# Graph network on one core: the 0/1 pick tiles are built in every pooling stage instead of once and stored

### What is the reference?

```
def _pool_max(h, edge_src, edge_dst):
    pooled = segment_max(h[edge_src], edge_dst, num_segments=N)
    return where((cnt > 0)[:, None], pooled, 0)

h1 = relu(embeddings @ Wp1.T + bp1)
p1 = _pool_max(h1, edge_src, edge_dst)
x  = relu(concatenate([embeddings, p1], axis=1) @ Wm1.T + bm1)
p2 = _pool_max(x, edge_src, edge_dst)
y2 = relu(concatenate([x, p2], axis=1) @ Wm2.T + bm2)
x  = layernorm(y2 + x, ln2_g, ln2_b)
p3 = _pool_max(x, edge_src, edge_dst)
y3 = relu(concatenate([x, p3], axis=1) @ Wm3.T + bm3)
x  = layernorm(y3 + x, ln3_g, ln3_b)
```

### What was edited?

The tensor that held the picks, its stores and their semaphores go. In all three stages the loads take the row of numbers, ScalarE subtracts, VectorE compares, and TensorE waits for VectorE's comparison in place of the load.

```
             def load_picks(n):
                 l, s = divmod(n, NT)
                 if n >= O_SLOTS:
                     sp.wait_ge(picks_used, used_by(n - O_SLOTS))
-                    if n - O_SLOTS < NT:
-                        sp.wait_ge(picks_out[n % O_SLOTS], 16 * ((n - O_SLOTS) // O_SLOTS + 1))
-                if l:
-                    sp.wait_ge(picks_out[s % O_SLOTS], 16 * (s // O_SLOTS + 1))
-                    picks = O[s * P:(s + 1) * P, :]
-                else:
-                    picks = IDX[POOL_OF[s]:POOL_OF[s] + 1, 0:CHUNKS * CHUNK].to_broadcast([P, CHUNKS * CHUNK])
+                picks = IDX[POOL_OF[s]:POOL_OF[s] + 1, 0:CHUNKS * CHUNK].to_broadcast([P, CHUNKS * CHUNK])
                 sp.dma_start(o_ring[:, n % O_SLOTS, :], picks).then_inc(picks_in[n % O_SLOTS], 16)
-
-            def store_picks(s):
-                sp.wait_ge(picks_built, s + 1)
-                sp.dma_start(O[s * P:(s + 1) * P, :], o_ring[:, s % O_SLOTS, :]).then_inc(picks_out[s % O_SLOTS], 16)
...
-                    if l == 0 and at == 4 and g + 1 < NPOOL:
-                        for s in POOLS[g + 1]:
-                            store_picks(s)
...
-            def pick(s):
-                v.wait_ge(picks_moved, s + 1)
-                v.tensor_scalar(o_ring[:, s % O_SLOTS, :], o_ring[:, s % O_SLOTS, :], 0.0, None, ALU.is_equal).then_inc(picks_built, 1)
+            def pick(l, s):
+                n = l * NT + s
+                v.wait_ge(picks_moved, n + 1)
+                v.tensor_scalar(o_ring[:, n % O_SLOTS, :], o_ring[:, n % O_SLOTS, :], 0.0, None, ALU.is_equal).then_inc(picks_built, 1)
...
                             if at == 1:
-                                if l == 0:
-                                    pick(s)
+                                pick(l, s)
                                 less_high(l, s)
...
             def parts(l, s):
                 n = l * NT + s
+                slot = n % O_SLOTS
+                own = neg_other if s != POOLS[POOL_OF[s]][0] else neg_own
+                act.wait_ge(picks_in[slot], 16 * (n // O_SLOTS + 1))
+                act.activation(o_ring[:, slot, :], o_ring[:, slot, :], ACT.Identity, bias=own[:, 0:1]).then_inc(picks_moved, 1)
                 if l == 0:
-                    slot = n % O_SLOTS
-                    own = neg_other if s != POOLS[POOL_OF[s]][0] else neg_own
-                    act.wait_ge(picks_in[slot], 16 * (n // O_SLOTS + 1))
-                    act.activation(o_ring[:, slot, :], o_ring[:, slot, :], ACT.Identity, bias=own[:, 0:1]).then_inc(picks_moved, 1)
                     act.wait_ge(h_ready, s // GT + 1)
...
-                            if l:
-                                pe.wait_ge(picks_in[n % O_SLOTS], 16 * (n // O_SLOTS + 1))
-                            else:
-                                pe.wait_ge(picks_built, s + 1)
+                            pe.wait_ge(picks_built, n + 1)
                             pe.wait_ge(low_done, n + 1)
```

More of the change, by code:

```diff
@@ L80, in build @@
     IDX = nc.dram_tensor("places", (NPOOL, NP), BF16, kind="Internal").ap()
-    O = nc.dram_tensor("picks", (NP, CHUNKS * CHUNK), BF16, kind="Internal").ap()
     ENDT = nc.dram_tensor("list_ends", (ENDS, 1), F32, kind="Internal").ap()
@@ L317, in build @@
         picks_in = [sem(f"picks_in{u}") for u in range(O_SLOTS)]
-        picks_out = [sem(f"picks_out{u}") for u in range(O_SLOTS)]
         picks_moved, picks_built, picks_used = sem("picks_moved"), sem("picks_built"), sem("picks_used")
@@ L519, in _ @@
                     sp.dma_start(absent[:, :], IDX[:, 0:CHUNKS * CHUNK]).then_inc(absent_in, 16)
-                    for s in POOLS[0]:
-                        store_picks(s)
                 running = S[l][0:CAP, :].rearrange("(p t) d -> p (t d)", p=P)
```

### What did one profiled run look like?

How to read it: one execution, slowest core, us unless ns; L and a number is a source line. 1 busy time by engine, 2 the same in 40 slices (tenths; PEclk the granted TensorE clock), 3 DMA queues, 4 the chain that set the end, 5 groups by cost and what they waited for, 6 DMA issues and landing times.

```text
span 2559.6 us, 35658 instructions
## 1 busy us (share of the span) xinstructions
PE 2059.7 (80%) x12221; PEld 1542.9 (60%) x12221; DVE 1637.0 (64%) x3040; ACT 674.8 (26%) x1379; POOL 1478.6 (58%) x1439
## 2 busy tenths in 40 slices
PE   2899699075779999799977687779987887999994
PEld 1777699075579988788856343337543464443363
DVE  8999855044663555633344469992689955699655
ACT  0000055033144543455543332211110011110015
POOL 2777777777777777771057727753567122476020
PEclk9655799587899999899988899999999998999997
DMA  8770165044145554455521348973578422577211
GB/s 330 277 212 2 27 175 160 0 130 114 42 129 149 150 141 121 119 144 152 150 68 42 115 167 302 331 276 107 189 272 273 140 83 93 194 269 253 66 29 63
DMA packets 168079, 387.58 MB, mean 151 GB/s; under 512 B 50269, under 2 KB 74951, under 8 KB 164716
## 3 DMA queue, kind: packets, MB, share of 16 engines
q1 hardware_dynamic: 114764, 320.30, 38.5%
q0 software_dynamic: 53152, 65.14, 9.3%
HBM read 256.02 MB, written 129.29 MB: 151 GB/s over the span
## 4 chain that ended last, share of the span: by engine, by line
PE 47%; POOL 15%; DVE 14%; issue 14%; DMA 6%; ACT 3%; DVEq 0%; POOLq 0%; ACTq 0%; SPq 0%; PEldq 0%
POOL adjacency L590 15%; PE bank L1809 14%; PE bank L1875 6%; PE bank L1660 5%; PE bank L1662 5%; PE bank L1664 5%; PE bank L1698 4%; PE bank L1804 3%; DMA a_ring<-adjacency 3%; DVE rings L1221 3%; DVE XA L1209 2%; PE bank L1723 2%; DMA rings<-pool_in,list_src 1%; DMA running_max<-rings 1%; ACT o_ring L1515 1%
## 5 line engine op out<-in xcount | busy, mean ns | idle before, releaser
L1809 PE MATMUL bank<-o_ring,h_parts 128*128 128x392 bf16 x3600 | 688.4, 337 | 122.4 <-DVE XA L1209 90.5
L1809 PEld LDWEIGHTS bank<-o_ring,h_parts 128*128 128x128 bf16 x3600 | 323.4, 99 | 468.5 <-DVE XA L1209 158.2
L674 POOL DMA_INDIRECT rings<-pool_in,list_src x408 | 404.4, 991 | 268.5 <-DVE rings L1221 142.5
L1209 DVE TENSOR_TENSOR XA<-bank,XA 128x784 f32<-128x784 f32 x480 | 465.2, 971 | 99.4 <-PE bank L1809 97.2
L649 POOL DMA_INDIRECT places_and_list<-il_val,il_idx x392 | 442.5, 1129 | 135.8 <-issue 130.6
L590 POOL DMA_INDIRECT adjacency<-total,place_i x392 | 403.5, 1029 | 147.0 <-issue 118.2
L995 DVE TENSOR_TENSOR lo_ring<-a_ring,hi_ring 128x640 fp32r<-128x640 f32 x250 | 203.8, 826 | 261.3 <-ACT x_hi_ring L1410 255.6
L1660 PE MATMUL bank<-hi_ring,x_hi_ring 128*128 128x320 f32 x1000 | 234.1, 316 | 28.8 <-DVE lo_ring L995 24.4
L1404 ACT ACTIVATE hi_ring<-a_ring 128x640 fp32r<-128x640 f32 x250 | 184.1, 736 | 218.5 <-DMA a_ring<-adjacency 196.9
L1662 PE MATMUL bank<-lo_ring,x_hi_ring 128*128 128x320 f32 x1000 | 231.3, 313 | 0.0
L1664 PE MATMUL bank<-hi_ring,x_lo 128*128 128x320 f32 x1000 | 230.8, 312 | 0.0
(11 more groups left out here) (279 smaller groups left out, 2954.5 us busy)
## 6 DMA issues: line engine op xcount, KB each, us to landing
a_ring<-adjacency SPq DMA_DIRECT2D x375, 320.0 KB
running_max<-rings SPq DMA_DIRECT2D x102, 512.0 KB, 3.7
adjacency<-AT SPq DMA_DIRECT2D x25, 1600.0 KB, 6.1
o_ring<-picks SPq DMA_DIRECT2D x50, 784.0 KB, 6.5
o_ring<-places SPq DMA_DIRECT2D x25, 784.0 KB, 6.4
picks<-o_ring SPq DMA_DIRECT2D x25, 784.0 KB, 4.9
rings<-pool_in,list_src POOLq DMA_INDIRECT x408, 4.4
pool_in<-AT SPq DMA_DIRECT2D x10, 640.0 KB, 3.3
```

Source lines behind the costliest of these rows:

```text
L674: pool.indirect_dma_start(out=g_ring[:, u, :], out_offset=None, in_=H[l], in_offset=bass.IndirectOffsetOnAxis(ap=list_src[:, t:t + 1], axis=0)
L1209: v.tensor_tensor(run, got, run, ALU.max).then_inc(chunk_free, 1)
L1809: last = pe.matmul(out[o], h_parts[:, m % H_SLOTS, part, f * P:(f + 1) * P], o_ring[:, m % O_SLOTS, cols[o]], start=l < 2 and part == 0 an ...
```

### How fast was the old version?

| | |
|---|---|
| median of 3 runs | 2551.58 us (2545.41 to 2553.07) |
| profiled execution | 2561.09 us, span 2559.6 us |
| TensorE matmul, VectorE, GpSimd, ScalarE busy in the span | 80%, 64%, 58%, 26% |
| the picks' matmuls (L1809) | 3600, busy 688.4 us, idle before them 122.4 us, most of it ended by VectorE |
| the chunk maximum (L1209) | 480, busy 465.2 us, mean 971 ns |
| ScalarE's subtraction in the picks (L1515) | 25, median 2893 ns |
| first picks' matmul to last | 1421.9 to 2455.6 us |

### What was predicted before the run?

Matmuls and VectorE were taken to share the bound in the pooling stages. Costs of 27 + 27 + 12 less 2 gave 64 us, taken as 61 with a few hidden: 2612 us, between 2592 and 2632.

### What happened to the run time?

Slower: a run takes 3.4% more time than it did.

| | before | after |
|---|---|---|
| median, 4 runs each | 2552.32 us | 2641.86 us |
| ratio, 95% interval | | 1.034 (1.0303 to 1.0377) |
| profiled execution, its span | 2561.09, 2559.6 us | 2643.08, 2641.6 us |

The kernel became 89.5 us slower. The prediction said 2612 us, so it is 30 us above that and outside the range. In the page after, these rows of the costliest groups show it (columns: line, engine, operation, tiles, shapes, count, then busy us, mean ns, and the idle time before with what ended it).

What follows compares the result with a forecast made beforehand.

Steps and rivals of the forecast that it cites:

- stores saved in the first stage: First stage: taking out 25 stores gives at most some 2 us, as VectorE was already busy 159.72 of 165 us.
- Pools of one tile: Second and third stage: each comparison costs 1.01 us where VectorE is full, 17 us in the second, about 10 in the third.
- Start of the stages: Second and third stage: two subtractions and two comparisons in a row before the first matmul cost 7 + 5 us.
- Pools of two tiles: Three per later stage: late load, then ScalarE, VectorE and matmuls wait; 5 and 4 us each, 15 + 12 = 27 us.
- A stall of 5.68 us as the price of one pool: Pools of two tiles: matmuls stand 5.68 us during the load and ScalarE chain, a price taken from the first stage.
- more matmul work in the later stages would cover part of it: Pools of two tiles, second and third stage: extra matmul work hides part of the 5.68 us, leaving 5 and 4 us.
- The way to no loss, DMA relief: First stage, freed of stores at DMA share 0.88, gives back 10 us or more: about 2550 us; within 0.3% chance 0.03.

### Why was the prediction wrong?

The main cause of the 89 us is a wait, not work. The picks are now built in every stage, at the second of the eight chunks of a pool. In a pool of two tiles VectorE stands there for ScalarE's subtractions (two in the first three of these pools, one in the fourth), from the second pool of a stage on also for a load that is issued only as the pool begins, and TensorE runs out of its two chunk buffers. With all work kept and only those two steps moved later in each engine's order the kernel took 2587.93 us instead of 2641.86: 54 of the 89 us came back, and the pools of two tiles took what they had taken before the change, within 2.1 us a stage. Of the rest 18 us lie in the pools of one tile and 11 at the start of the second and third stage, by the differences between the traces before and after.

- **That stores saved in the first stage bring nearly nothing, -2 us:** it took 4 us more instead, for which no cause was found. The DMA share there fell from 0.88 to 0.76, and VectorE stayed the limit (155.01 of 163 us busy). Part of it is scatter: with a wait for the load added to the later stages alone, the first stage still was that of the kernel before, and its pools 5 to 20 took 207.99 us, against 205.91 in the kernel before and 210.13 after the change.
- **Pools of one tile, a comparison of 1.01 us each where VectorE is full:** 17 + 10 us said, 11.1 + 6.8 measured. The mechanism held (in the late pools of the second stage 9.17 us became 10.02, in those of the third 12.63 became 12.80), but the comparison took 0.97 us, and some pools had a gap for it.
- **Start of the stages, two subtractions and comparisons in a row:** 7 + 5 us said, 6.9 + 4.4 measured. With the subtraction of these tiles left out 0.1 + 1.1 us of it remained.
- **Pools of two tiles, 5 and 4 us in each of three per stage, 27 us in all:** this is the step that failed. The pools of two tiles cost 32.2 + 25.5 us. The three of each stage in which two tiles are built lost 5.2, 10.3 and 12.9 us in the second stage and 5.4, 7.4 and 11.5 in the third, 53 us in all; the fourth, for which nothing was taken, lost 3.9 and 1.2. The mechanism was the one named; the size was taken from the first stage, whose pools run beside no gathers and stores of the list, and the later ones do. A store of the list stands ahead of the loads in SyncE's order, and gathers and stores share the DMA engines with them: in the third pool of the second stage ScalarE could begin 9.0 us after the pool began, 3.8 us in the first stage, and TensorE stood 10.63 us against 5.68. With the list's work begun behind these pools ScalarE began after 3.7 us and TensorE stood 4.89; the three pools lost 18.4 us in the second stage and 7.8 in the third, 26 us against the 27 predicted, and the kernel took 2616.08 us. So without the list's work beside them these pools cost in sum what was predicted, though not as it was split (15 + 12 us were said), so part of the agreement is luck. The other half of the loss came with the list's work. The 5.2 us by which ScalarE begins later divide in the trace into 2.26 of late issue and 2.96 of slow landing; they were not tried apart.
- **A stall of 5.68 us as the price of one pool:** too low already in the first stage. The 48 matmuls behind it took 10.06 us instead of 8.12, at a mean granted clock of 0.80 instead of 1.00, so that pool lost some 7.6 us.
- **That more matmul work in the later stages would cover part of it:** borne out only with the list's work out of the way, and then mostly in the third stage, where each of the three pools lost 2.0 to 2.9 us; in the second they lost 4.9 to 6.8. With the list's work in these pools they lost 5.2 to 12.9 us, and little of it showed.
- **The parts of the chain do not add up one by one.** The wait for the load with no work added cost 9 us (2562.85 against 2553.86 us). With the subtraction left out, but load and comparison in place, the kernel stood 42 us above the kernel before (2595.82 us), 27 of them in the pools of two tiles. The reading that fits, not tested by itself, is that a chain of waits costs little until TensorE has worked through the four chunks that it can do meanwhile (8.6 us in the third pool of the second stage).
- **The way to no loss, DMA relief:** did not happen.

### What carries over to other kernels?

A cost copied from another stage is only as good as the likeness of the stages: check what else shares the queue, the engines and the order there, and price the whole period of a pool, with TensorE's slower clock behind a stall (2.1 us after one of 10.63 us), not just the idle time in front of one instruction. When work moves into an in-order engine, its place in the order matters more than its length: here 1 us comparisons and 2.9 us subtractions on engines with room cost 54 us by standing ahead of ready work, and next to nothing when put at the seventh chunk. And look at the load's distance first: a ring that holds just the pool in use and the next one let the loads from the second pool of a stage on start only as the pool began. A deeper ring was not tried.

### What did the runs show of the hardware?

- The first of two loads of a picks' tile (784 KB each into SBUF) let ScalarE begin 4.1 us after issue in the first stage (1446.14 to 1450.22), where GpSimd ran only the small gathers of the list's ends, and 7.0 us after it in the second stage of the changed kernel, with gathers of rows and stores of the list beside it (1859.07 to 1866.11). With the list's work moved out of that pool it was 4.0 us (1839.36 to 1843.31).
- In-order engines pass a wait on: VectorE's list step and chunk maxima stood behind a comparison, GpSimd's gather stood 13.61 us for that step. The Trainium skill, Perfetto Trace Analysis, per-engine timelines, calls ScalarE, VectorE and GpSimd strict FIFO; the trace agrees.
- ScalarE's subtraction on 3136 elements took 2.89 us whether its data were fresh from DMA or long there, VectorE's comparison of the same tile 0.97 us. The Trainium skill, ScalarE: Activation LUTs, what ACT_TABLE_LOAD costs, gives about 280 ns + 0.833 ns per element for an activation with a bias per partition, an estimate of 2.89 us for this one; the trace agrees.
